# Spreading expert gates with a contraction over all 128 rows instead of 16

**Profile.** The page is one execution under the profiler, slowest core; times in us unless marked ns, Lnnn a source line. Parts: engine busy times, 40 slices in busy tenths (PEclk is TensorE's granted clock), DMA queues, the critical chain, the costliest instruction groups (busy, mean ns, idle before and its releaser), DMA issues.

```text
span 2547.9 us, 50971 instructions
## 1 busy us (share of the span) xinstructions
PE 2478.7 (97%) x21057; PEld 944.1 (37%) x21057; DVE 2113.7 (83%) x2093; ACT 1936.6 (76%) x3561; POOL 86.2 (3%) x89
## 2 busy tenths in 40 slices
PE   9999999999999999997988999999999999999989
PEld 4433333333333333333443333333333333333343
DVE  6799999999999999724358999999999999999044
ACT  4388888888888888873321888888888888888921
POOL 4200000000000000001000000000000000000000
PEclk8799999999999999997985999999999999999989
DMA  4311111111110000021001000000000000000000
GB/s 172 114 38 40 39 40 40 39 40 39 40 40 31 29 29 30 6 101 53 4 24 50 20 30 30 30 30 30 30 30 30 30 30 30 30 30 9 2 1 9
DMA packets 38323, 93.53 MB, mean 37 GB/s; under 512 B 5604, under 2 KB 17032, under 8 KB 37832
## 3 DMA queue, kind: packets, MB, share of 16 engines
q1 hardware_dynamic: 36568, 89.87, 10.1%
q10 hardware_dynamic: 1520, 0.37, 0.1%
HBM read 73.18 MB, written 15.74 MB: 35 GB/s over the span
## 4 chain that ended last, share of the span: by engine, by line
PE 92%; DVE 6%; DMA 1%; ACT 1%; issue 0%; ACTq 0%; POOL 0%; DVEq 0%; POOLq 0%
PE ps L1177 34%; PE ps L1133 28%; PE ps L1158 15%; DVE m_part L846 5%; PE ps L1292 4%; PE ps L1300 3%; PE ps L1089 1%; PE ps L1057 1%; PE ps L1190 1%; PE ps L1123 1%; PE ps L1312 1%; DMA w_att<-in_wq 0%; ACT probs L666 0%; PE ps L1268 0%; PE ps L1098 0%
## 5 line engine op out<-in xcount | busy, mean ns | idle before, releaser
L846 DVE TENSOR_REDUCE m_part<-ps 128x2 f32<-128x1024 f32 (+1 forms) x1664 | 1944.2, 1185 | 131.3 <-PE ps L1158 115.2
L666 ACT ACTIVATE probs<-ps 128x512 f32<-128x512 f32 (+1 forms) x3264 | 1761.4, 595 | 273.3 <-PE ps L1133 159.0
L1177 PE MATMUL ps<-probs,v_all 128*9 128x256 f32 x13056 | 1010.8, 381 | 1.5 <-ACT o_raw L646 0.3
L1133 PE MATMUL ps<-q_ring,k_ring 35*128 35x512 f32 x3264 | 866.0, 497 | 0.3
L1158 PE MATMUL ps<-k_ring,q_ring 33*128 33x512 f32 (+1 forms) x3328 | 718.6, 409 | 25.6 <-DVE m_part L846 22.7
L1133 PEld LDWEIGHTS ps<-q_ring,k_ring 35*128 35x128 f32 x3264 | 344.5, 183 | 708.4 <-ACT probs L666 622.3
L1177 PEld LDWEIGHTS ps<-probs,v_all 128*9 128x9 f32 x13056 | 194.2, 88 | 572.6 <-ACT probs L666 503.3
L1158 PEld LDWEIGHTS ps<-k_ring,q_ring 33*128 33x128 f32 x3328 | 347.0, 191 | 89.5 <-DVE m_part L846 74.8
L620 ACT ACTIVATE v_all<-ps 128x512 f32<-128x512 f32 (+1 forms) x26 | 15.2, 584 | 86.1 <-PE ps L1089 86.1
L719 ACT ACTIVATE probs<-ps,b_col 128x512 f32<-128x512 f32 x32 | 20.2, 683 | 66.9 <-PE ps L1292 66.9
L876 DVE RECIPROCAL den_t<-den_t 128x256 f32<-128x256 f32 x2 | 3.5, 1753 | 78.2 <-DMA o_t<-o_raw 78.2
(11 more groups left out here) (145 smaller groups left out, 641.6 us busy)
## 6 DMA issues: line engine op xcount, KB each, us to landing
k_ring<-k_parts SPq DMA_DIRECT2D x372, 96.0 KB
k_ring<-k_parts SPq DMA_DIRECT2D x124, 112.2 KB
big<-in_mask_t SPq DMA_DIRECT2D x10, 640.0 KB, 11.8
k_parts<-k_ring SPq DMA_DIRECT2D x12, 512.0 KB, 3.1
k_parts<-big SPq DMA_DIRECT2D x12, 512.0 KB, 3.1
q_ring<-q_parts SPq DMA_DIRECT2D x120, 32.0 KB
big<-in_w SPq DMA_DIRECT2D x1, 2048.0 KB, 9.5
ctx_t<-in_w SPq DMA_DIRECT2D x1, 2048.0 KB, 9.4
```

The lines of the kernel that those rows point to most:

```text
L666: A(probs[0:k, n % PSLOTS, HALF * half:HALF * half + HALF], ps[0:k, e_bank(unit), :], ACT.Exp, scale=SCALE).then_inc(sem(f"exp_done{l}"), 1)
L846: V.tensor_reduce(m_part[:, h % 2, :, p, c], mx(n % 2)[:, :, 0:chunk_w[c]], AX.X, ALU.max).then_inc(sem(f"mx_done{l}"), 1)
L1133: pe.matmul(bank, k_ring[row:row + ROWS_EXP, koff:koff + P], q_ring[row:row + ROWS_EXP, qoff:qoff + HALF], start=not masked, stop=True).th ...
L1177: mm = pe.matmul(ps[32 * g:32 * g + VW, 7, 0:QGW], v_all[:, t, h, :], probs[:, n % PSLOTS, QGW * g:QGW * g + QGW], start=(t == 0), stop=(t ...
```

**Old kernel.**

| what | before |
|---|---|
| time, median of 3 runs | 2549.92 us (2549.12 to 2550.63) |
| span of the profiled execution | 2547.9 us |
| TensorE (PE) busy | 2478.7 us, 97% |
| VectorE (DVE) busy | 2113.7 us, 83% |
| ScalarE (ACT) busy | 1936.6 us, 76% |
| GpSimd (POOL) busy | 86.2 us, 3% |
| chain that ended last | PE 92%, DVE 6% |
| the chain by line: L1292 / L1300 / L1312 | 4% / 3% / 1% |

**Computes.**

```python
gates = jnp.einsum('bns,bnse->ebn', combine, onehot)   # 8 experts x 1024 tokens
def body(acc, params):
    w1, b1e, w2, b2e, g = params
    h = gelu(jnp.einsum('bnd,df->bnf', xn, w1) + b1e)
    y = jnp.einsum('bnf,fd->bnd', h, w2) + b2e
    return (acc + g[..., None] * y, None)
out, _ = jax.lax.scan(body, jnp.zeros_like(x), (W1, b1, W2, b2, gates))
```

**Patch.** The gates' tile, the picking weights and the output biases get 128 rows. Rows 16 and up of the weights are zero; those of `gate_t` hold what the query ring left there. GpSimd clears the two weights' tiles before they are filled, and the DMA queue waits for that before it loads the biases.

```diff
-        gate_t = q_ring[0:2 * E, 0:TQ]
+        gate_t = q_ring[:, 0:TQ]
...
-        b2_sb = sb("b2_sb", [2 * E, 2, C])
-        pick_e = sb("pick_e", [2 * E, E], F32R)
+        b2_sb = sb("b2_sb", [P, 2, C])
+        pick_e = sb("pick_e", [P, E], F32R)
...
             def setup():
                 attention_weights(sp, 1)
+                sp.wait_ge(sem("constants"), 1)
...
-                link(nc.gpsimd.tensor_tensor(pick_e[:, :], ident_f[0:2 * E, 0:E], ident_f[0:2 * E, E:2 * E], ALU.add))
+                link(nc.gpsimd.memset(pick_e[:, :].bitcast(F32), 0.0))
+                link(nc.gpsimd.memset(b2_sb[:, :, :], 0.0))
+                link(nc.gpsimd.tensor_tensor(pick_e[0:2 * E, :], ident_f[0:2 * E, 0:E], ident_f[0:2 * E, E:2 * E], ALU.add))
...
-                A(gate_t[:, :], flat(ps[0:2 * E, 6:8, :]), ACT.Identity).then_inc(sem(f"gate_t{l}"), 1)
+                A(gate_t[0:2 * E, :], flat(ps[0:2 * E, 6:8, :]), ACT.Identity).then_inc(sem(f"gate_t{l}"), 1)
...
-                    pe.matmul(ps[:, 6 + half, :], pick_e[:, e:e + 1].broadcast_to([2 * E, P]),
+                    pe.matmul(ps[:, 6 + half, :], pick_e[:, e:e + 1].broadcast_to([P, P]),
                               gate_t[:, HALF * half:HALF * half + HALF], start=True, stop=True
```

**After the run.** Change in run time: -0.46%.

| | before | after |
|---|---|---|
| time, median of 22 runs each | 2552.15 us | 2540.74 us |
| ratio after / before | | 0.9954, 95% interval 0.9939 to 0.997 |
| span of the profiled execution | 2547.9 us | 2547.2 us |
| first experts' loop, first `down` to last `bias_out` | 110.82 us | 104.77 us |
| second experts' loop, first `up` to last `bias_out` | 90.73 us | 84.14 us |

The kernel got faster by 0.46%, which is 11.7 us of 2552.15 (15.6 to 7.7 us by the interval). Each time is the median of 22 executions; one of the 22 of after, 2579.71 us, was a slow run and doesn't enter the ratio.

A forecast was written before the change was run, and what follows sets the result against it. TensorE was taken to bound both expert loops: 33 x 0.20 + 33 x 0.19 = 12.9 us of drains saved, with about 0.4 us of clears added, net -12.5 us, gave 2537.4 us, range 2534.5 to 2544.

The forecast's parts named there:

- What bounds: Both expert loops: TensorE bounds them, so all 12.9 us of saved drains lie on the chain.
- The loops never wait for VectorE: Both expert loops: they never wait for VectorE or ScalarE, so the 12.9 us saved is all on the chain.
- Drains in and out: Expert loops: each change between 16 and 128 contracted rows drains TensorE, 0.20 us going in and 0.19 coming out.
- The time of one pass: Gate spreads: two fp32r passes of 512 columns take 0.44 us in attention, so 0.20 us of each spread isn't streaming.
- The count: Expert loops: 33 entries at 0.20 us and 33 exits at 0.19, from 32 spreads and four bias pairs, 12.9 us.
- a rival: Spreads: their drain comes from the fp32/fp32r switch, which stays; only bias pairs gain 1.2 us, 2549.1 us; one in ten.
- The strongest way to the other side: Spreads: full-height fp32r passes or weight loads cost 0.2 us more on 32 spreads, no drains go; 2556.7 us.
- The clears: Two GpSimd clears ahead of the constants VectorE's first maximum waits for: about 0.4 us added, likely on the path.
- The wait added to the DMA queue: DMA queue, new wait: over long before it is reached.

The follow-up runs named there:

- the one without the clears: The kernel before with every 16-row spread issued twice in a row into the same bank; 2559.23 us, ratio 1.0027 (1.0011 to 1.0042).

**Why the prediction was right.**

The main cause is time that TensorE loses, here called a drain, at each change between products that contract over 16 rows and products over 128. The 16-row gate spreads and bias products stood between 128-row products, and each change of row count cost 0.19 to 0.20 us on the chain. With 128 rows everywhere both expert loops, in which TensorE is busy without a break, got shorter by 6.05 and 6.59 us, 12.64 together, and the kernel went from 2552.15 to 2540.74 us (ratio 0.9954).

**What bounds.** The prediction said that TensorE alone bounds both loops, so that everything saved there comes off the end. It held but for one wait: TensorE was busy for 104.77 of 104.77 and 84.14 of 84.14 us after the change, counted from the first `down` and the first `up`. Ahead of that, the first `down` of the first layer waits for VectorE's product with the spread gate (0.70 us on the chain), and took 3.70 us before and after. "The loops never wait for VectorE" was wrong by this one wait.

**Drains in and out.** The prediction read 0.20 us of a 0.42 us spread as the drain going in and 0.19 to 0.20 us of the `down` behind it as the drain going out. Measured: a spread fell from 0.42 to 0.23, `down` from 3.63 to 3.43 in the first layer and from 1.91 to 1.72 in the second, a bias pair from 1.05 to 0.86. The kernel before shows no `down` of 3.43 us; the prediction took that figure over from the eight pieces of `up`, and the change showed it to be right.

**A reading that came out right by luck.** The time of one pass, 0.22 us, was read off attention, where two 512-column passes take 0.44 us, as if one followed the other. The kernel before shows another reading (start us, us, what; L1089 contracts over 128 rows, L1133 over 35, L1158 over 33; of two pieces of L1133 or of L1158 one takes rows from 0 on and the other rows from 64 on):

```profile
36.58 1.09 PE ps L1089 x8
37.67 0.42 PE ps L1158 x2
...
113.69 0.43 PE ps L1133 x2
114.12 0.24 PE ps L1158 x2
114.36 0.55 PE ps L1177 x8
```

Behind another low pair, two passes take 0.24 us together, as long as a single one of the changed kernel (0.23), so they run side by side; behind 128-row products a pair takes 0.42 to 0.43. The 0.44 us were thus one pass and one drain, and half of it happened to be the time of a pass.

**The count.** It counted 33 entries and 33 exits, 12.9 us. The exit behind the first layer's opening spreads was hidden by the wait for VectorE, so 31 changes in the first window and 34 in the second gave 12.64 us, 0.194 each.

**Row count and not number format.** The prediction kept one chance in ten for a rival: the drain belongs to the switch between fp32 products and the fp32r spread. It fell: the spreads are still fp32r between fp32 products, and pay nothing at 128 rows. With the bias products alone put back at 16 rows, fp32 beside fp32, `down` took 3.63 us behind them, and the loops got 1.15 us longer.

**What makes two products different.** Here the prediction spoke only of 16 against 128 rows. With the products over 64 rows nothing was gained (2552.49 us, ratio 1.0002, 0.9985 to 1.0018); over 80 rows all was (2542.42 us, ratio 0.9959, 0.9945 to 0.9974). So the row counts needn't be equal; what counts is whether both products lie on the same side of a boundary somewhere between 64 and 80 rows. Whether there are further boundaries at lower counts stays open: no run put 16 rows beside 64. With each 16-row spread issued twice, the second cost 0.23 us against 0.43 for the first: it is the change that costs, not the low product.

The Trainium skill, TensorEngine Tiling (Array Packing), "Tiling Modes", says that the array can be split by rows into parts of 64 or 32 and that "Changing tiling mode (not just tile) drains the TensorE". The traces agree, at 0.19 to 0.20 us for each change, if a product over few rows counts as such a mode, which no trace names. Its list of modes fits the two runs above, a drain for 64 rows beside 128 and none for 80: a contraction over more than 64 rows can only be the untiled one.

**The strongest way to the other side**, that full-height passes cost more by themselves, didn't come: a spread over 128 rows takes 0.23 us, and the second of two over 16 rows takes 0.23 us as well.

**The clears.** They were put at 0.4 us. The chain of constants took 0.53 us longer:

```profile
26.77 0.10 POOL L518 MEMSET pick_e<- 128x8 f32 x1
26.93 0.31 POOL L519 MEMSET b_sb<- 128x256 f32 x1
27.33 0.19 POOL L520 TENSOR_TENSOR pick_e<-ident_f 16x8 fp32r<-16x8 f32 x1
27.61 0.30 POOL L521 TENSOR_SCALAR ident_r<-ident_f 128x128 fp32r<-128x128 f32 x1
```

These are the last constants in GpSimd's timeline after the change. From the start of the clear of `m_pad` at 23.28 us (23.54 before) to the end of the last line at 27.91 us (27.64 before) it is 4.63 us against 4.10. VectorE's first maximum starts right after it in both. Whether this half microsecond reaches the end was not isolated: the kernel with 64 rows has the clears and keeps every drain, and its 2552.49 us against 2552.31 is within the noise. The wait added to the DMA queue cost nothing, as forecast: its loads of the output biases start at 119.3 us, and the constants were ready at 27.9. 12.64 less 0.53 is 12.1 us; the 11.4 us between the medians and the 11.7 us of the ratio agree with it within the interval.

**The number.** 2537.4 us was worked out from the 2549.92 us of the first three runs. Over 22 runs the kernel before took 2552.15, and that shift of 2.2 us is most of the 3.3 us between the forecast and the measured 2540.74; the size of the change was forecast as 12.5 and measured as 11.4.

**What to carry to other kernels.**

Look in the chain for a short product that takes about twice its streaming time, with the product behind it 0.2 us too long: where one contracts over few rows and the other over many (16 or 64 against 128 here), zero rows that bring the short one to 80 or 128 cost no TensorE time here. It pays only where TensorE sets the end and the changes can't be saved by placing the low products next to each other: in this kernel 65 changes were worth 12.6 us, and a second 16-row product right behind a first added only its 0.23 us. The padded rows of the streamed side must hold finite numbers, since they meet zero weights.

**What the runs showed of the hardware that wasn't expected.**

The time to clear and load more rows is small: 0.31 us on GpSimd for 128x256, and a 128-row weight load of 0.19 us against 0.18 at 16 rows.

Attention seems to pay the same drain far more often than the experts did. There each of some 1630 rounds (13056 pieces of L1177, eight a round) goes from 128-row products to 35-row ones and back, and the way in costs about 0.20 us (0.43 us for a pair against 0.24 behind another low pair). As an estimate from these rows that is about 320 us of the 2548, if every round pays it. Its neighbours differ in columns too, its low products run in pairs side by side, and nothing was tried: fewer and longer groups of low products would be the thing to test.

Between the profiled executions of before and after, the largest difference lies near the start, in when TensorE's clock rises. In the profiled execution of after, the granted clock was 0.50 (1.2 GHz) from 30 to 60 us, and a round of keys and values there took 8.3 us; in the one before it was 0.86 from 30 to 45 us and 1.00 (2.4 GHz) from 45 to 60, with rounds of 4.8 us. TensorE was busy for all of those 15 us windows in both, and the work of a round is the same. In the other four profiled executions the granted clock was 0.54 to 0.58 from 30 to 45 us and 1.00 from 45 to 60, also in the one without the clears. The stretch took 12.5 us more, as much as the whole gain of the change, so one profiled span of each kernel would have shown no difference. What decides the moment at which the clock rises stays open; no experiment here was aimed at it.
